# Four chained layers of gated scan and feed-forward: gate turn, weight sums and rounding moved, expert transfers held behind the keys

**Trace summary.** One profiled execution on the slowest core, in us unless ns is written; L12 is line 12 of the kernel. 1 busy time (PEld: TensorE's weight loads), 2 busy tenths in 40 slices (PEclk: granted clock), 3 DMA queues, 4 the chain that ended last, 5 costly groups with the idle time before them and its releaser, 6 DMA issues.

```text
span 60.7 us, 991 instructions; the slowest of 8 cores (59.2 to 60.7 us)
## 1 busy us (share of the span) xinstructions
PE 48.1 (79%) x322; PEld 40.9 (67%) x322; DVE 48.9 (81%) x130; ACT 35.2 (58%) x69; POOL 22.6 (37%) x43
## 2 busy tenths in 40 slices
PE   3999999999999999929644699984197988990920
PEld 3999999988896688719432259963195746880810
DVE  1079956688997997999969989999999498999620
ACT  0856459396038779649739928999594483340000
POOL 4469607205958764046960700079013000000000
PEclk9999999999999999999999855999975699999999
DMA  0797999999999999999989997520000000000002
GB/s 0 213 230 190 264 277 261 329 315 344 364 375 340 302 362 364 248 176 207 267 270 324 313 297 281 211 92 32 11 0 0 0 0 0 0 0 0 0 0 86
DMA packets 2984, 11.15 MB, mean 184 GB/s; under 512 B 476, under 2 KB 1164, under 8 KB 2212
## 3 DMA queue, kind: packets, MB, share of 16 engines
q1 hardware_dynamic: 2692, 10.92, 60.0%
q10 hardware_dynamic: 288, 0.19, 1.0%
HBM read 10.97 MB, written 0.13 MB: 183 GB/s over the span
## 4 chain that ended last, share of the span: by engine, by line
PE 44%; DVE 40%; ACT 5%; issue 4%; POOL 1%; DVEq 0%; POOLq 0%
PE ps L936 11%; PE ps L893 11%; DVE back L589 7%; DVE hid L807 4%; PE ps L1107 3%; DVE st L623 3%; PE ps L1054 2%; DVE hid L812 2%; DVE bn L798 2%; DVE act L859 2%; PE ps L1081 2%; DVE wsum L745 2%; DVE wg L638 2%; PE ps L1074 2%; DVE h L724 2%
## 5 line engine op out<-in xcount | busy, mean ns | idle before, releaser
L893 PE MATMUL ps<-ones 128*128 128x128 f32 x70 | 13.6, 349 | 4.3 <-DVE hid L812 1.8
L893 PEld LDWEIGHTS ps<-ones 128*128 128x128 f32 x70 | 11.9, 251 | 5.1 <-DVE hid L812 2.0
L589 DVE TENSOR_TENSOR_SCAN back<-row,ps 128x255 f32<-128x255 f32 x16 | 10.2, 666 | 0.0
L344 POOL TENSOR_SCALAR raw<-raw,w_inv 128x1024 f32<-128x1024 f32 (+1 forms) x5 | 5.7, 1142 | 7.4 <-DVE w_inv L611 7.4
L936 PE MATMUL ps<-y,up_w 128*128 128x128 f32 (+1 forms) x52 | 7.1, 285 | 0.0
L956 PE MATMUL ps<-dn_w,h 128*128 128x256 f32 (+1 forms) x26 | 6.7, 394 | 0.0
L936 PEld LDWEIGHTS ps<-y,up_w 128*128 128x128 f32 (+1 forms) x52 | 6.1, 186 | 0.5 <-issue 0.2
L584 DVE TENSOR_TENSOR_SCAN mix<-ps,row 128x128 f32<-128x128 f32 x16 | 5.8, 405 | 0.0
L956 PEld LDWEIGHTS ps<-dn_w,h 128*128 128x128 f32 (+1 forms) x26 | 4.5, 190 | 1.2 <-issue 0.7
L317 POOL TENSOR_SCALAR bonus<-bonus 128x256 f32<-128x256 f32 x3 | 2.5, 848 | 5.8 <-DVE comb L712 3.3
L434 ACT ACTIVATE w_abs_out<-raw 128x1024 bf16<-128x1024 f32 (+1 forms) x4 | 3.7, 936 | 0.0
(11 more groups left out here) (175 smaller groups left out, 112.8 us busy)
## 6 DMA issues: line engine op xcount, KB each, us to landing
raw<-in_l_w SPq DMA_DIRECT2D x2, 1024.0 KB, 15.6
gate_raw<-in_w_gate SPq DMA_DIRECT2D x2, 1024.0 KB, 28.7
rows<-in_rows_in SPq DMA_DIRECT2D x1, 1024.0 KB, 25.5
lin_raw<-in_w_lin SPq DMA_DIRECT2D x1, 1024.0 KB, 30.9
up_w<-in_w_up SPq DMA_DIRECT2D x1, 688.0 KB, 7.0
dn_w<-in_w_dn SPq DMA_DIRECT2D x1, 640.0 KB, 11.2
up_w<-in_w_up SPq DMA_DIRECT2D x1, 512.0 KB, 8.6
dn_w<-in_w_dn SPq DMA_DIRECT2D x1, 512.0 KB, 11.7
```

The lines of the kernel that those rows point to most:

```text
L344: nc.gpsimd.tensor_scalar(raw[i][:, part], raw[i][:, part], w_inv[:, i:i + 1], ROUND, ALU.mult, ALU.add).then_inc(w_round, 1)
L589: return nc.vector.tensor_tensor_scan(to[:, c, k, 0:T - 1][:, ::-1], row[:, c, k, 1:T][:, ::-1], decay(l, c, T - 1), 0.0, ALU.add, ALU.mult)
L893: nc.tensor.matmul(ps[:, bank, 0:P], ones[:], ones[:], start=True, stop=True)
```

**Old kernel.**

- time, 3 runs: 62.41 us median (62.15 to 62.93)
- profiled execution: 62.71 us; span 60.7 us on the slowest core (59.2 to 60.7), granted clock 0.943
- busy, share of the span: TensorE 48.1 us (79%), VectorE 48.9 (81%), ScalarE 35.2 (58%), GpSimd 22.6 (37%)
- chain that ended last: TensorE 44%, VectorE 40%, ScalarE 5%, issue 4%, GpSimd 1%
- reverse scan (L589), 128x255: 16 of them, 666 ns each
- rounding of weights on GpSimd (L344), 128x1024: 1142 ns in the mean
- mean and inverse of layer 2's first weights (L609, L611): from 28.16 to 28.50 us
- the same of its second weights, between the two statistics (L798): 39.34 to 39.68 us
- two norm steps of layer 2 (L812), 128x512: begin at 43.00 us, 1.42 together
- first product of layer 0's gate (y0, L685): begins at 10.33 us
- first logarithm and exponential for layers 1 and 2 (L420, L421): 21.57 and 22.24 us, 0.63 and 0.72 long
- sum of half the first weights of layer 2 on ScalarE (L434): begins at 22.87 us, 1.04 long

**Reference program.**

```python
def cond(r, k, v, w, u, time_emb):            # per sequence, f32
    tf = sigmoid(sum(time_emb))
    decay = exp(-exp(w)) * (0.5 + 0.5 * tf)
    ek = exp(minimum(k, 30)); ekv = ek * v
    nf, df = forward scans of ekv, ek;  nb, db = reverse scans      # a = a * decay + b
    euk = exp(minimum(u + k, 30))
    num = nf + nb - ekv + euk * v;  den = df + db - ek + euk
    return sigmoid(r) * num / maximum(den, 1e-8) * (0.8 + 0.2 * tf)

def ffn0(x):   # shared 256-176-256 expert and 2 of 8 routed experts, silu(x W1) W2, softmax router
def ffn1(x, gamma, W):      # x*rms*gamma quantised to 8 bits per row, W to -1, 0, 1 by mean(|W|), product
def ffn2(x, w1, b1, g, b, w2, b2):   # 256-1024-256, both as in ffn1; silu, gelu, layer norm between
def ffn3(x, w_gating, w_linear):     # 256-1024-256 in fp8: gelu(x Wg) * (x Wf), then W_linear
```

**Change tried.**

- All transfers behind the keys wait until the second key transfer has landed; the first weights of layer 2 are transferred ahead of the last block of down weights instead of behind it. ScalarE loads its table before it issues x's transfer.
- First stage: the clamp of the second half of the keys moves from VectorE to GpSimd, with a second bound that changes nothing; the bonus of layer 0 is made like those of the other layers (two exponentials, cap on GpSimd) instead of shift and clamp on VectorE; x's product with the identity stands after the forward sums of the first denominator, not behind the denominator.
- `back` gets three buffers, one for layers 0 and 2, one for layer 1, one for layer 3 (before: one for layers 0 to 2, one for layer 3); the order of the scans on VectorE is changed.
- The sum of the second half of layer 2's first weights moves from VectorE to ScalarE; the other half is summed ahead of the reciprocal of layers 1 and 2; `weight_scale(1)` and its sum on TensorE stand behind the quantisation of y.
- Gate 1 is turned after the last down product, the turn with gamma has a signal of its own.
- `weight_scale(2)` moves from between the statistics to between the two silu halves; GpSimd rounds the second weights of layer 2 in two parts, one after silu and one after the norm.

```diff
+BACK_OF = (0, 1, 0, 2)
@@ sync
             sp.dma_start(k_rest[:], k_rest_in).then_inc(ld_rest, 16)
+            sp.wait_ge(ld_rest, 16)
...
             for b in range(UP_BANKS):
+                if b == UP_BANKS - 1:
+                    sp.dma_start(raw[1][:], l2_w1).then_inc(ld_w[1], 16)
...
-            sp.dma_start(raw[1][:], l2_w1).then_inc(ld_w[1], 16)
@@ gpsimd
+            def cap_rest():
+                pool.wait_ge(ld_rest, 16)
+                nc.gpsimd.tensor_scalar(k_min_rest[:], k_rest[:], LIMIT, LOWEST, ALU.min, ALU.max).then_inc(k_min_r, 1)
...
-            pool.wait_ge(ld_heads, 16)
-            for c in range(CH):
-                nc.gpsimd.tensor_scalar(wide_gamma[:, c], idf, gamma[:, c:c + 1], None, ALU.mult).then_inc(gamma_done, 1)
+            cap_rest()
             row_kv(0, k_own[:])
             row_kv(1, k_rest[:])
+            cap_bonus(0)
             bonus_kv(0)
+            pool.wait_ge(ld_heads, 16)
+            for c in range(CH):
+                nc.gpsimd.tensor_scalar(wide_gamma[:, c], idf, gamma[:, c:c + 1], None, ALU.mult).then_inc(gamma_done, 1)
...
+            pool.wait_ge(z_silu, 2)
             ternary(2, slice(0, HID))
+            pool.wait_ge(h_norm, 2)
             ternary(2, slice(HID, 2 * HID))
@@ scalar
+            tables_of(LN_EXP)
             nc.scalar.dma_start(x_ch[:], x_in).then_inc(ld_x, 16)
-            tables_of(LN_EXP)
...
-            act_e.wait_ge(shifted, CH)
-            nc.scalar.activation(bonus[:, 0, :, 0], bonus[:, 0, :, 0], ACT.Exp).then_inc(bonus_exp, 1)
+            bonus_of(0)
...
             weights_abs(0)
             tables_of(LN_EXP)
+            weights_abs(1)
             act_e.wait_ge(den_sum, 2)
             recip(mix[:, 1:3, :, 0], mix[:, 1:3, :, 0])
-            weights_abs(1)
...
             square_y(1)
+            weights_abs(2)
             ternary_out(0, 1)
-            weights_abs(2)
...
             weights_abs(3)
+            weights_abs(4)
@@ vector
-            shift(0, 0)
-            shift(0, 1)
...
-            dve.wait_ge(ld_rest, 16)
-            nc.vector.tensor_scalar(k_min_rest[:], k_rest[:], LIMIT, None, ALU.min).then_inc(k_min, 1)
...
             scan_forward(2, 0)
+            scan_forward(1, 1)
             scan_forward(3, 0, (1,))
-            scan_forward(3, 1, (0,))
             weigh(1)
-            dve.wait_ge(den_sum, 1)
             scan_back(2, 0)
             weigh(2)
-            scan_forward(1, 1)
             scan_back(1, 1)
             scan_forward(2, 1)
+            scan_back(2, 1)
+            weight_scale(0)
             dve.wait_ge(out_scale, 2)
             gate(1)
-            scan_back(2, 1)
-            weight_scale(0)
-            dve.wait_ge(ld_w[1], 16)
-            nc.vector.tensor_reduce(wsum[:, 4:5], raw[1][:, HID:2 * HID], AX.X, ALU.add,
-                                    apply_absolute_value=True).then_inc(w_abs_dve, 1)
+            scan_forward(3, 1)
...
-            weight_scale(1)
             dve.wait_ge(rms, 1)
...
             dequant(0)
+            weight_scale(1)
             gate(2)
             back_of(3, 0, 0)
...
-            scan_forward(3, 1, (1,))
             apply_gate(2)
...
                                                ALU.mult).then_inc(z_silu, 1)
+                if n == 0:
+                    mean = sent(weight_mean(2))
+            after(mean)
+            weight_inverse(2)
             for n in range(2):
                 dve.wait_ge(h_gelu, n + 1)
                 stats = sent(nc.vector.bn_stats(bn6[:, n], half_of(hid, n)))
-                if n == 0:
-                    weight_scale(2)
@@ tensor
+            for c in range(CH):
+                keep_x(c)                      # the product of xT that stood behind den0
+            pe.wait_ge(bonus_cap, 1)
...
-                    if r == ROUTED - 1:
-                        turn_gate(1)
                     mm = down(SHARED + r)
             mm.then_inc(down_done, 1)
+            turn_gate(1)
+            turn_gamma()
+            pe.wait_ge(bonus_v, 3)
+            pe.wait_ge(backed2, 2)
+            add_up(sums2_ps, 2, 1, num2_sum)
+            pe.wait_ge(y_ready, 1)
+            warm(2)
+            turn_y(1)
             pe.wait_ge(w_scale, 1)
             weights_total(1)
-            pe.wait_ge(bonus_v, 3)
-            pe.wait_ge(forward, 7 * CH + 1)
-            pe.wait_ge(backed2, 2)
-            add_up(sums2_ps, 2, 1, num2_sum)
-            warm(2, 4)
-            turn_y(1)
```

More of the change, by code:

```diff
@@ L49 @@
 H_PIECES = ((0, HALF_C), (HALF_C, HC))
-ABS_PIECES = ((0, 0, CH * C), (1, 0, HID), (2, 0, HID), (2, HID, 2 * HID), (1, HID, 2 * HID))
+ABS_PIECES = ((0, 0, CH * C), (1, 0, HID), (1, HID, 2 * HID), (2, 0, HID), (2, HID, 2 * HID))
+BACK_OF = (0, 1, 0, 2)
 WU = 2 * LAYERS * CH
@@ L59 @@
 E8MAX = 240.0
+LOWEST = -3.0e38
 QMAX = 127.0
@@ L126, in build @@
         row = sb("row", [P, CH, 2, T])
-        back = sb("back", [P, CH, 2, T])
-        back3 = sb("back3", [P, CH, 2, T])
+        back = sb("back", [P, 1 + max(BACK_OF), CH, 2, T])
         mix = sb("mix", [P, LAYERS, CH, 2, TOK])
@@ L203, in build @@
         gate_ps = [None, ps[:, 0, 0:C], ps[:, 1, 0:C]]
-        gate_gamma_ps = ps[:, 0, C:2 * C]
+        gate_gamma_ps = ps[:, 1, C:2 * C]
         turn_y_ps = ps[:, 4, 0:C]
@@ L225, in build @@
         cond_sum, exps, decays, out_scale = (sem(n) for n in ("cond_sum", "exps", "decays", "out_scale"))
[L226 to L229, removed]
+        k_min, k_min_r, ek_ready, kv_ready, ones_set, memset_done = (
+            sem(n) for n in ("k_min", "k_min_r", "ek_ready", "kv_ready", "ones_set", "memset_done"))
+        bonus_exp, bonus_cap, bonus_v, back0_done, den0, den0_log, den0_cap, recip0, num0 = (
+            sem(n) for n in ("bonus_exp", "bonus_cap", "bonus_v", "back0_done", "den0", "den0_log",
                              "den0_cap", "recip0", "num0"))
@@ L239, in build @@
             sem(n) for n in ("up_done", "act_done", "spread", "weighted", "down_done"))
[L240 to L243, removed]
+        w_abs, w_total, w_scale, w_round, w_quant, w8_gate, w8_lin = (
+            sem(n) for n in ("w_abs", "w_total", "w_scale", "w_round", "w_quant", "w8_gate", "w8_lin"))
+        x_ready, xb_ready, gate_turned, gam_turned, gam_ready, tanh_ready, y_ready, sumsq, rms, inv_rms, dq_ready = (
+            sem(n) for n in ("x_ready", "xb_ready", "gate_turned", "gam_turned", "gam_ready", "tanh_ready", "y_ready", "sumsq",
                              "rms", "inv_rms", "dq_ready"))
@@ L315, in cap_bonus @@
             def cap_bonus(l):
-                pool.wait_ge(bonus_exp, 1 + CH * l)
-                nc.gpsimd.tensor_scalar(bonus[:, l, :, 0], bonus[:, l, :, 0], CEILING, None, ALU.min).then_inc(
+                pool.wait_ge(bonus_exp, CH * (l + 1))
+                nc.gpsimd.tensor_scalar(bonus[:, l, :, 0], bonus[:, l, :, 0], CEILING, 0.0, ALU.min,
+                                        ALU.max).then_inc(
                     bonus_cap, 1)
             def bonus_kv(l):
[L321 to L324, removed]
+                pool.wait_ge(bonus_cap, l + 1)
                 nc.gpsimd.tensor_tensor(bonus[:, l, :, 1], bonus[:, l, :, 0], k_own[:], ALU.mult).then_inc(bonus_v, 1)
             def add_bonus(l, k, scans):
-                pool.wait_ge(bonus_cap, l)
+                pool.wait_ge(forward, scans)
                 if k:
                     pool.wait_ge(bonus_v, l + 1)
-                pool.wait_ge(forward, scans)
+                else:
+                    pool.wait_ge(bonus_cap, l + 1)
                 nc.gpsimd.tensor_tensor(mix[:, l, :, k], mix[:, l, :, k], bonus[:, l, :, k], ALU.add).then_inc(
@@ L337, in add_back @@
                 pool.wait_ge((backed1, backed2)[l - 1], 1 + k)
-                nc.gpsimd.tensor_tensor(mix[:, l, :, k], mix[:, l, :, k], back[:, :, k, 0:TOK], ALU.add).then_inc(
+                nc.gpsimd.tensor_tensor(mix[:, l, :, k], mix[:, l, :, k], back[:, BACK_OF[l], :, k, 0:TOK], ALU.add).then_inc(
                     signal, 1)
@@ L364, in _ @@
             nc.gpsimd.memset(hid[:, HID:HID + 1], (HID * L2_EPS) ** 0.5).then_inc(memset_done, 1)
+            cap_rest()
+            row_kv(0, k_own[:])
+            row_kv(1, k_rest[:])
+            cap_bonus(0)
+            bonus_kv(0)
             pool.wait_ge(ld_heads, 16)
@@ L367, in _ @@
                 nc.gpsimd.tensor_scalar(wide_gamma[:, c], idf, gamma[:, c:c + 1], None, ALU.mult).then_inc(gamma_done, 1)
-            row_kv(0, k_own[:])
-            row_kv(1, k_rest[:])
-            bonus_kv(0)
             cap_bonus(1)
@@ L382, in _ @@
             add_back(2, 0, 2, den_sum)
-            add_bonus(1, 1, 6 * CH + 1)
+            add_bonus(1, 1, 5 * CH + 1)
             add_back(1, 1, 3, num1_sum)
@@ L457, in _ @@
             nc.scalar.dma_start(heads[:], heads_in).then_inc(ld_heads, 16)
+            tables_of(LN_EXP)
             nc.scalar.dma_start(x_ch[:], x_in).then_inc(ld_x, 16)
-            tables_of(LN_EXP)
```

(94 more changed lines are left out.)

**Forecast.** Bound by a chain of waits: TensorE up to 18 us, mostly VectorE from 19 to 27, then passing between engines. Terms 0.2 - 0.1 + 0.85 - 0.9 - 0.15 = -0.1, plus 0.1 for later transfers: 62.4 us, range 61.3 to 63.6.

**After the run.** Slower: a run takes 1.0% more time than it did.

| | before | after |
|---|---|---|
| time, median of 20 runs | 62.48 us (62.02 to 64.69) | 63.30 us (62.64 to 65.41) |
| ratio | | 1.010, 95% interval 1.006 to 1.014 |
| profiled execution | 62.71 us, cores 59.2 to 60.7 | 64.22 us, cores 58.4 to 62.4 |
| median core (span), median of 11 executions each | 59.85 us | 59.5 us |
| slowest core above the median core, same executions | 0.75 us | 1.6 us |

What follows compares the result with a forecast made beforehand.

Steps and rivals of the forecast that it cites:

- 0.1 us for the transfers that start later: All layers: weight transfers starting some 2 us later hold down products in places, adding 0.1 us.
- its unlikely case: Last down weights and first half of layer 2 weights land over 1.5 us late: 63.8 us; over 2% slower: 0.14.
- x's product ahead of the denominator: +0.2: First stage: first denominator ends some 0.9 us later, logarithm and reciprocal follow, y0 gets about 0.2 us of it.
- Layer 1 up to y_tok, without the reduction of 1.20 us on VectorE: 0.1 off: Layer 1: VectorE's reduction goes but ScalarE sums both weight halves; 0.1 us net gain, 0.6 possible either way.
- The mean and inverse ahead of gate 2: +0.85: Layer 1: the second weights' scale ahead of gate 2 and a scan moves the x update from 30.79 to near 31.65.
- the 1.1 used: Layer 1: the forecast shift of gate 2, from 29.40 to near 30.5 us.
- the two terms given for it, 0.58 and 0.34: Layer 1, ahead of gate 2: 0.58 us for the sum on TensorE, 0.34 for mean and inverse.
- Layer 2: 0.9 and 0.15 off: Layer 2: centrings 0.9 us shorter with GpSimd's rounding split around them; mean and inverse leaving the statistics' gap, another 0.15.

**Why the prediction missed the direction.**

The time had been put at 62.4 us, no change; measured were 63.3 us against 62.48, inside the range given but slower beyond the measurement's uncertainty.

**The failed step: 0.1 us for the transfers that start later.** The change lets every weight transfer wait until the second half of the keys has landed. Without that one wait the changed kernel took 61.36 us beside 62.63 of the kernel before, ratio 0.979, instead of 63.3. This wait in the transfer queue is the main cause of the measured outcome: it costs 1.9 us where 0.1 had been put. Put alone into the kernel before, it brought 63.57 us or more in every one of four runs. Of the kernels with the changed steps, the three timed with the wait took 62.70 to 63.80 us and the three without it 61.36 to 61.85 us. The prediction had seen the delay (2 us) and named both waits that came, the last down weights and the first half of layer 2's weights, but gave them only to its unlikely case. Two microseconds fit a core whose keys land 2.6 us after their issue, as on the slowest core of the kernel before; across the cores of the changed kernel they took 2.6 to 3.9 us, so that the first weight transfer was issued 2.1 to 3.4 us later, and the metric is the slowest of eight. In one execution of the changed kernel three cores, all with early keys, waited for no weights; TensorE waited on cores 1, 2, 4 and 6, and ScalarE also on core 5. On the slowest core TensorE stood still for 1.95 us and then ran six products at a granted clock of 0.51, ScalarE stood still for 2.20 us, and layer 1's gated input y_tok began at 29.07 us where core 0 had it at 26.08. The changed order of transfers has a part in where it bites: with 1024 KB of layer 2's weights ahead of it, the last block of down weights landed only 1.1 to 2.6 us before TensorE came to it on the cores of the kernel without the wait, which is less than most of these delays. With the old order and the wait kept (63.80 us), ScalarE waited instead. The queue was saturated for most of the first 36 us, so its idle stretch from 4.7 to 6.2 us had no place later where it could be made up before the weights were needed. The Trainium skill (DMA: Bandwidth & Descriptors, Rules for kernel authors) says to issue the DMA early, do compute, and wait on its semaphore late. The 1.9 us agree; what a late issue lost here was the queue's time.

**x's product ahead of the denominator: +0.2.** The prediction let the logarithm and the reciprocal slide by 0.9 us and 0.2 of it come through. Between cores whose first sum starts at the same 6.32 us and whose keys are early, the router's product moved from 10.69 to 11.11 us, +0.4. But with the product put back and no wait in the queue the kernel took 61.85 us beside 61.36 (ratios 0.988 and 0.979), as the cores with late keys wait for GpSimd there and the product in its new place fills that wait. So the term was no cost for the slowest core.

**Layer 1 up to y_tok, without the reduction of 1.20 us on VectorE: 0.1 off.** Too small. Without the wait in the queue y_tok starts at 25.6 us in the median core, 26.4 before: 0.8 earlier, although ScalarE sums the weights ahead of the reciprocal. The reduction of 1.20 us on VectorE was indeed the last thing ahead of y_tok, and the sums on ScalarE fit into its slack while transfers come in time. With the wait in the queue all of it is lost again. That the 0.8 us are the reduction's is read from the traces; no run isolates it from the new order of scans, the third buffer and the clamp on GpSimd.

**The mean and inverse ahead of gate 2: +0.85.** Right in mechanism, 0.67 measured (3.93 to 4.60 us from y_tok to the update of x, on every core). Gate 2 itself moved by 1.05 us from y_tok, near the 1.1 used, though the two terms given for it, 0.58 and 0.34, add to 0.92. The update moved by less, as gate and scan had ended before it in the kernel before. With mean and inverse behind gate 2 and the scan, and the wait kept, the step is 3.94 us, and the changed kernel falls by 1.3% to 62.70 us, to the level of the kernel before.

**Layer 2: 0.9 and 0.15 off.** Right: 1.00 and 0.18. With the rounding in one go again, but the mean and inverse early, the step from centring to norm takes 1.95 us instead of 1.45; before it was 2.45. Half comes from splitting the rounding and half is left for starting it some 0.9 us earlier, measured from the statistics. The Trainium skill (SBUF — State Buffer, SBUF: two separate sides) has VectorE operations with two SBUF inputs and GpSimd operations that read SBUF take turns on a shared port pair, each for a whole instruction. The trace agrees that both are held up: in the kernel before the second centring took 1.60 us while GpSimd rounded, 0.74 with GpSimd idle, and GpSimd's second rounding 1.55 us instead of 1.12. It doesn't show turns without any overlap: two roundings and two centrings, 3.7 us one after the other, took 3.2 us together (the ends on GpSimd are rough).

**Unforeseen: +0.2 between the update of x and z.** On core 0 TensorE's second turn of y took 0.69 us instead of 0.44, and the granted clock from 31.6 to 34.1 us was 0.50 after and 1.00 before. It was not isolated by a run. It isn't what makes the kernel slower: the kernel without the wait has the same 5.35 us and is the fastest.

By the steps, without the wait: -0.8 to y_tok, which holds the first stage, +0.67, +0.2, -0.18 and -1.0 make -1.1 us; measured -1.3. With the wait, +1.9.

Open: why the keys land at such different times. With the wait they took either 2.6 to 2.9 us or 3.6 to 4.2 us in each of 24 cores in three traces, changing cores from execution to execution; without it up to 4.9 us, and 2.6 to 4.0 in the kernel before. Late keys can make a core slow without any wait in the queue, as the core that waited 2.29 us for the cap of the bonus and ended at 62.0 us shows. Nor do late keys alone fix how long a core waits: in the changed kernel TensorE waited 1.16 us for down weights on a core whose clamp of the keys began at 4.05 us, and not at all on one where it began at 4.98.

**What to carry to other kernels.**

Don't hold back a saturated transfer queue for a small, urgent load. Here the wait did bring the keys sooner, the clamp beginning at 4.1 us in the median core with it and at 5.0 without it (three traces each), but the router's product came no sooner in the median core (10.75 us with it, 10.63 without it), and the time grew by 1.9 us. Where the time is that of the slowest core, read the landing times and spans of all cores before giving a wait a price, and give it the price of the worst. An engine's in-order list punishes an instruction that waits for a far sum: put it behind independent work, as moving mean and inverse behind one gate and one scan was worth 0.8 us.

**What the runs showed of the hardware.**

The second key transfer, 128 KB and issued at 1.16 us on every core, took from 2.6 us (kernel before, core 2) to 4.9 us (no wait in the queue and x's product put back, core 5) to land, and an otherwise empty queue didn't make it fast: with the weights held back it still took 3.6 us on core 1. A wait of 1.95 us on TensorE was followed by a granted clock of 0.51, at which 6 products of 128x256 took 2.88 us instead of 1.54; but after a wait of 2.10 us at the same place (mean and inverse moved back, core 7) the clock stayed at 1.00 and they took 1.54 us. Whether a wait brings the clock down can't be told from its length in these traces.
